# Who waits for the last landed rows, and where the first gather reads its row numbers

## The diff under test

The two waits at the end of GpSimd's program are removed. VectorE makes them instead, after its last scaling, with its own count of the adds. The semaphore `all_landed` that it then raises is read by nobody. At the first gather the copy of three columns of row numbers (`idx_first`) and the wait for it are removed; the indirect DMA takes its row numbers from the table `row_in` itself.

```diff
-        idx_first = sb("idx_first", [P, WIDE], U32)
...
+        all_landed = sem("all_landed")
...
             def first_gather():

-                pool.tensor_copy(idx_first[:, :], row_in[:, 0, :]).then_inc(idx_in_set, 1)
-                pool.wait_ge(idx_in_set, 1)
+                pool.sem_inc(idx_in_set, 1)
                 pool.sem_inc(gathers_begun, 1)
                 for i in range(WIDE):
                     pool.indirect_dma_start(xg_first[:, i, :], None, xs_d,
-                                            bass.IndirectOffsetOnAxis(ap=idx_first[:, i:i + 1], axis=0)
+                                            bass.IndirectOffsetOnAxis(ap=row_in[:, 0, i:i + 1], axis=0)
                                             ).then_inc(first_gathered[i], 16)
...
-            pool.wait_ge(y_added, pool.snap(added, min_val=16, max_val=48 * TMAX))
-            pool.wait_ge(x_gathered, (t1 + 1) * (16 * WIDE))
...
             y_scaled(t0 - 1, E - 1)
+
+            dve.reg_alu(added, added, last_blocks, ALU.add)
+            dve.wait_ge(x_gathered, (t0 + 1) * (16 * WIDE))
+            dve.sem_inc(all_landed, 1)
+            dve.wait_ge(y_added, dve.snap(added, min_val=16, max_val=48 * TMAX))
+            dve.sem_inc(all_landed, 1)
```

## The program it belongs to

```python
x = x + conv_attention(_ln_c(x), ...)          # (2, 256, 32, 32)
t = _to_tokens(x)                              # 2048 tokens x 256
xt = _ln_t(t)
gate = softmax(xt @ Wg)                        # 8 experts
topv, topi = top_k(gate, 2)
scores = zeros((T, 8)).at[arange(T)[:, None], topi].set(topv / (sum(topv) + 1e-6))
out = 0
for e in range(8):
    h = gelu(xt @ W1[e] + b1[e])               # 256 -> 1024
    out = out + (h @ W2[e] + b2[e]) * scores[:, e:e + 1]
x = _from_tokens(t + out, x)
```

## The kernel as it stood

| | before |
|---|---|
| time, median of 3 runs | 391.78 us (390.69 to 393.12) |
| profiled execution: its own time | 395.59 us |
| its span | 393.8 us |
| TensorE busy | 358.5 us, 91% of the span |
| VectorE busy | 248.2 us, 63% |
| ScalarE busy | 243.4 us, 62% |
| GpSimd busy | 168.8 us, 43% |
| chain that ended last | PE 77%, DVE 8%, ACT 6%, issue 4%, POOL 2% |

### Its profile

The page is one execution under the profiler, slowest core; times in us unless marked ns, Lnnn a source line. Parts: engine busy times, 40 slices in busy tenths (PEclk is TensorE's granted clock), DMA queues, the critical chain, the costliest instruction groups (busy, mean ns, idle before and its releaser), DMA issues.

```text
span 393.8 us, 8094 instructions
## 1 busy us (share of the span) xinstructions
PE 358.5 (91%) x2352; PEld 322.7 (82%) x2353; DVE 248.2 (63%) x612; ACT 243.4 (62%) x503; POOL 168.8 (43%) x212
## 2 busy tenths in 40 slices
PE   5989979999999978899999999999999999999910
PEld 4434557788788977899999999999999999999910
DVE  5948468788686699684537546786378747735310
ACT  2486556668756687486538566886478766755400
POOL 5800000001104464725535554763667755754560
PEclk8699998999999886899999999999999999999975
DMA  7910000000003179366422373366823841432351
GB/s 257 290 44 0 2 1 2 0 0 2 0 2 108 46 279 321 99 218 204 109 38 46 56 229 78 42 165 162 250 53 61 232 89 42 56 56 42 40 67 15
DMA packets 22539, 37.45 MB, mean 95 GB/s; under 512 B 2432, under 2 KB 17152, under 8 KB 22368
## 3 DMA queue, kind: packets, MB, share of 16 engines
q1 hardware_dynamic: 14896, 25.41, 19.3%
q0 software_dynamic: 7600, 11.61, 16.9%
HBM read 27.64 MB, written 9.37 MB: 94 GB/s over the span
## 4 chain that ended last, share of the span: by engine, by line
PE 77%; DVE 8%; ACT 6%; issue 4%; POOL 2%; DVEq 0%; ACTq 0%; POOLq 0%
PE banks L1337 11%; PE banks L1339 11%; PE banks L1338 11%; PE banks L1693 8%; PE banks L1695 8%; PE banks L1697 8%; PE banks L1375 5%; PE banks L1452 4%; PE banks L1566 2%; PE banks L1636 2%; PE banks L1370 2%; ACT prob L713 2%; POOL out_rows L608 1%; PE banks L1522 1%; PE banks L1358 1%
## 5 line engine op out<-in xcount | busy, mean ns | idle before, releaser
L856 ACT ACTIVATE h_raw<-banks,b1t 128x384 f32<-128x384 f32 (+1 forms) x112 | 61.8, 552 | 69.6 <-PE banks L1339 69.6
L1275 DVE TENSOR_TENSOR h_lo<-h_raw,h_hi 128x384 fp32r<-128x384 f32 (+1 forms) x112 | 55.8, 501 | 66.2 <-ACT h_hi L859 65.3
L608 POOL DMA_INDIRECT out_rows<-y_out,idx_out x36 | 66.7, 1852 | 40.9 <-DVE y_out L1266 31.6
L1693 PE MATMUL banks<-w_hi,h_hi 128*128 128x256 f32 x288 | 82.9, 288 | 0.5 <-DVE h_lo L1275 0.2
L1697 PE MATMUL banks<-w_hi,h_lo 128*128 128x256 f32 x288 | 81.3, 282 | 0.0
L1695 PE MATMUL banks<-w_lo,h_hi 128*128 128x256 f32 x288 | 81.3, 282 | 0.0
L1337 PE MATMUL banks<-x_hi,w_hi 128*128 128x256 f32 (+2 forms) x224 | 69.5, 310 | 1.2 <-DVE x_lo L1305 1.1
L1339 PE MATMUL banks<-x_hi,w_lo 128*128 128x256 f32 (+2 forms) x224 | 68.8, 307 | 0.0
L1338 PE MATMUL banks<-x_lo,w_hi 128*128 128x256 f32 (+2 forms) x224 | 68.8, 307 | 0.0
L859 ACT ACTIVATE h_hi<-banks,b1t 128x384 fp32r<-128x384 f32 (+1 forms) x112 | 61.8, 551 | 0.0
L1693 PEld LDWEIGHTS banks<-w_hi,h_hi 128*128 128x128 f32 x288 | 54.8, 190 | 1.5 <-DVE h_lo L1275 1.1
(11 more groups left out here) (220 smaller groups left out, 660.9 us busy)
## 6 DMA issues: line engine op xcount, KB each, us to landing
w_raw<-in_w SPq DMA_DIRECT2D x16, 1024.0 KB, 8.0
xn_rows<-xn SPq DMA_DIRECT2D x2, 1056.0 KB, 4.7
x<-in_x_tok SPq DMA_DIRECT2D x4, 512.0 KB, 6.0
out_rows<-x SPq DMA_DIRECT2D x1, 2048.0 KB, 9.3
b2b<-in_b SPq DMA_DIRECT2D x1, 1024.0 KB, 4.7
xg<-xn_rows,idx_in POOLq DMA_INDIRECT x45, 3.0
out_rows<-y_out,idx_out POOLq DMA_INDIRECT x36, 4.3
out_rows<-x POOLq DMA_DIRECT2D x1, 384.0 KB, 3.4
```

Source lines behind the costliest of these rows:

```text
L608: pool.indirect_dma_start(out_d, bass.IndirectOffsetOnAxis(ap=idx_out[:, i:i + 1], axis=0), y_out[:, i, :], None, compute_op=ALU.add).then ...
L856: act.activation(h_raw[j % RING][:, 0:w], banks[:, j % RING, 0:w], ACT.Gelu, bias=bias)
L1275: dve.tensor_tensor(h_lo[:, j, 0:w], h_raw[j % RING][:, 0:w], h_hi[:, j, 0:w].bitcast(F32), ALU.subtract).then_inc(h_split, 1)
L1693: pe.matmul(out, h_hi[:, j, r], w_hi[e % 2][:, c], start=j == 0 and i < 2, stop=False, skip_group_check=True)
```

## On the chip

New time over old: 0.9934, so faster.

With the change the kernel took 389.93 us (median of 10 runs, 388.05 to 394.09). The kernel before, run beside it, took 392.85 us (median of 10). The ratio is 0.9934, with a 95% interval from 0.9905 to 0.9963: 2.6 us of 392, and by the interval 1.5 to 3.7 us. Ratios here come from the faster executions alone (a later series leaves out one of 1931 us), so this one isn't the quotient of the two medians, which is 0.9926. A second series of 12 runs gave 0.9938 (0.9893 to 0.9982).

What follows compares the result with a forecast made beforehand. The prediction took GpSimd's last scatters and a 7.3 us end of program to bound the end, TensorE's filler matmuls the first gather: 391.78 - 1.2 - 0 = 390.6 us, range 388.8 to 392.3.

Steps and rivals of the forecast that it cites:

- the likeliest case: Whole kernel: the time stays within 1% of before, chance 0.90, against 0.07 for faster and 0.03 for slower.
- the term at the end: End of GpSimd's program: its own end starts before the last rows land; up to 2.0 us go, 1.2 us counted.
- an "if" in the prediction: End of program: if GpSimd's own end is the long part of the 7.3 us without work, up to 2.0 us go.
- the other "if": End of program: if the end waits for the last rows' transfers anyway, nothing is gained.
- The first gather: Start of the experts' work: gather perhaps 0.3 us earlier, but TensorE's 5.16 us of filler matmuls set the start; 0 us counted.

## Afterwards

### Why the prediction's range held, and which term was low

The main cause of the gain is the program's end. GpSimd's program used to wait for the last landed rows, and only then began the stretch of about 7.1 us, without any instruction in the trace, that stands between GpSimd's last work and the end of the span. With the wait on VectorE that stretch begins while the rows still travel. From the start of the last add to the end it was 11.05 us before, 8.84 us after the change, 8.85 and 8.91 us in two executions with the end changed alone, and 11.02 us with the first gather changed alone. That is 2.2 us of 392, or 0.56%; the interval of the measured gain, 0.66% (0.37 to 0.95%), holds it.

Point by point:

- The forecast was 390.6 us, and no change over 1%. Measured were 389.93 us and 0.66% faster: the range held and the likeliest case came. That the time came so close is partly luck: a gain of 1.2 us was forecast from a base of 391.78 us, and a gain of 2.6 us (1.5 to 3.7) was measured against a base of 392.85 us.
- The step that was off is the size of the term at the end. The prediction read up to 2.0 us from the rows (last copy over at 384.52, landing near 386.5) and counted 1.2 us, a value between that and nothing, in case the end were common to all engines or waited for the transfers. It measured 2.2 us, all of it. The landing was read well: in the kernel before it came 3.7 us after the start of the last add, near 386.45, 1.9 us behind GpSimd's last copy. The other 0.3 us is GpSimd's step from the landing to the start of its end; that is argued, not shown.
- That the long part of the end is GpSimd's own was an "if" in the prediction. It is shown by two runs of the whole change with idle work added: with VectorE kept busy for 1.15 us behind its wait the end came 8.91 us after the last add, as if nothing had been added; with GpSimd kept busy, 2.8 us longer, it came 11.86 us after it, 3.0 us later. In the times the idle work on GpSimd cost more than these 3.0 us (the ratio to before was 1.0086, and 3.0 us would make it 1.001); the rest isn't explained.
- That the end waits for the transfers anyway was the other "if". It doesn't hold the stretch up. With VectorE kept busy the chain of waits shows the landing 3.67 us after the start of the last add, and the traffic of the last add ends 3.2 to 3.4 us after its start in the kernel before, after the change and with GpSimd kept busy alike. By the 3.67 us, an estimate for the two others, the stretch was 7.07 us where it began about 1.9 us ahead of the landing (after the change), and 7.28 us where it began 0.9 us behind it (with GpSimd kept busy).
- The first gather was counted as nothing, since TensorE's filler matmuls, and not the rows, would set the start of the experts' work. It is nearly nothing: from the table of row numbers to ScalarE's first `x_hi` 6.55 us before and 6.51 after, and with this part alone 6.43 us and a ratio of 0.9998 (0.9954 to 1.0042). The reason given was only half of it. The gather started 0.16 us sooner, not 0.3. And the fillers are not alone in setting the start: after the change TensorE stood 0.19 us for the second block's rows. There the sooner start was eaten up, since the second gather lasted 1.43 us straight from the table and 1.33 us from the copied numbers; in two executions at the same clock the second block's transposes began 6.03 us (whole change) and 6.04 us (end alone) behind the table. In two other executions, whose 26 filler matmuls took 5.00 and 5.01 us, it was worth 0.1 us: 6.53 us from the table to `x_hi` with the copy, 6.43 without.

What stays open is what fills the 7.1 us. The Trainium skill, "Runtime: NRT & Kernel Launch", section "The ~15µs preamble/postamble breakdown", lists stages after a kernel: waiting for all engines, resetting semaphores, rearming the DMA rings. An estimate from its figures is a sum of about 5.0 us. No run here shows which of them the span holds. With VectorE kept busy the span ended 4.07 us behind VectorE's last instruction (383.23 to 387.3), less than that sum, so here the span doesn't hold all of these stages one after another behind the last engine; behind GpSimd's last instruction it ended 7.15 us later, more than the sum.

Open, too, is why the time of the end alone didn't show its 2.2 us clearly (ratios 0.9992 and 0.9971, both intervals holding 1 as well as 0.9944): that the end makes the gain is shown in the traces, not in the times of this half alone. Both of its profiled executions had one gather of 5.08 us in place of 1.22; so had one of two with the whole change. Whether that gather is more frequent with the copy than without can't be told from so few traces.

### What to carry to other kernels

Look at the time between the last instruction in the trace and the end of the span, and ask which engine's program ends last before it. If it is GpSimd, waiting for its own stores, let another engine that has nothing more to do make that wait; here that took 2.2 us off the end. And where single executions differ by more than the change is worth, measure the change by the stretch of the trace in which it acts (here from the last add to the end: the same to 0.1 us in the five executions with the wait on VectorE alone, 8.83 to 8.91 us), not by the spans.

### What the runs showed of the hardware that was not expected

- The same gather, the third of its tile near 300 us, took 1.22 us on GpSimd in three profiled executions (one of the kernel before, two with both changes) and 5.08 us in five, in versions with either change and with both; where it took 5.08 us, the stretch from the first `x_hi` to the last add took 223.6 to 224.2 us instead of 220.1 to 220.5. It is the largest single difference between executions after the routing, and nothing here says what sets it off.
- The first 150 us differ by nearly 5 us from one execution to another, with the granted clock in the first 30 us at 0.79 or 0.80 in the two long ones and at 0.89 or 1.00 in the others. The clock of the first 30 us doesn't order them all: the two at 1.00 wrote the table at 152.22 us, the four at 0.89 at 151.10 to 151.40.
- An indirect gather that takes its row numbers right after a semaphore starts 1.05 us after the table is written (151.32 to 152.37). With a copy between, it starts 1.19 us after it (156.19 to 157.38): the copy of 0.18 us and the wait for it cost 0.14 us.
